# Cross-attention on one core: a fixed merged TensorE order per unit, and the small maximum one score read later

## The edit

Two strings fix the order of the 26 fills, 13 products and 17 score uses of a unit, one for plain and one for masked stages. TensorE now gives nine instead of seven score uses of the unit after the next, without the pause of two turns. In the masked stage the order of the four heads in the first pass is 2, 0, 3, 1 instead of 0, 2, 1, 3. VectorE takes a unit's small maximum after the first score read of the next unit. The local stage keeps the old order.

```diff
-PAUSE = 2
+PLAIN = "FVSFSFFVSFFSVFFSVFSFVSFFFSVFSFVFSFVSFFVSVSFFSVFFSVFSFVSF"
+HIDDEN = "FSVFSFFVFSSFVFFSFVSFFSVVFFSSVFFFSVVFSFFSVSFFSVFFSFVFSVFS"
...
-        self.turn, self.ahead = (2, 5) if self.local else (3, 7)
-        self.pause = 0 if self.local else PAUSE
-        self.tail, self.gap = (3, 2) if self.local else (16, 6)
+        self.order = "" if self.local else HIDDEN if mask else PLAIN
+        self.turn, self.ahead, self.late = (2, 5, 0) if self.local else (3, 9, 1) if mask else (3, 9, 1)
+        self.tail, self.gap = 3, 2
...
-            qt, c, i = j // (2 * HG), j // HG % 2, (0, 2, 1, 3)[j % HG]
+            qt, c, i = j // (2 * HG), j // HG % 2, (2, 0, 3, 1)[j % HG]
...
-                def unit(n, par, first=False):
-                    for k, j in r.pieces(first):
+                def unit(n, par, first=False, after_first=False):
+                    for at, (k, j) in enumerate(r.pieces(first)):
                         if j is None:
                             keep_rows(1 - par, r.slot(par, k), r.use(n, k))
                         else:
                             piece(n, par, k, j, first)
-                    keep_maxima(n, par, first)
+                        if r.late and not first and at == r.late - 1:
+                            keep_maxima(n - 1, 1 - par, after_first)
+                    if not r.late:
+                        keep_maxima(n, par, first)
...
+                def merged(n, par, prev, ahead, todo):
+                    f, p, v = 0, 0, 0
+                    for what in r.order:
+                        if what == "F":
+                            fills(n, par, f // PAIRS, f % PAIRS)
+                            f += 1
+                            if ahead is None and f == r.fills // 2:
+                                heads_out(r, range(0, NT // 2))
+                        elif what == "V":
+                            if v >= BEHIND:
+                                product(n, par, v - BEHIND)
+                            elif prev:
+                                product(n - 1, 1 - par, r.kt - BEHIND + v)
+                            v += 1
+                        else:
+                            if p < len(todo):
+                                d, k = todo[p]
+                                piece(n + d, (par + d) % 2, k, half=f % 2)
+                            elif ahead == "rest" and p == r.uses - 1:
+                                pe.wait_ge(m_ok, r.u0 + UNITS)
+                                turn(1, 1, r.use0 + UNITS * r.uses - 1)
+                            p += 1
...
                     todo = [(1, k) for k in range(r.ahead, r.uses)] if ahead else []
                     if ahead == "unit":
-                        todo += [None] * r.pause + [(2, k) for k in range(r.ahead)]
-                    elif ahead:
+                        todo += [(2, k) for k in range(r.ahead)]
+                    if r.order:
+                        merged(n, par, prev, ahead, todo)
+                        return
+                    if ahead == "rest":
                         todo += [None]
```

More of the change, by code:

```diff
@@ L1066, in unit @@
                             piece(n, par, k, j, first)
-                    keep_maxima(n, par, first)
+                        if r.late and not first and at == r.late - 1:
+                            keep_maxima(n - 1, 1 - par, after_first)
+                    if not r.late:
+                        keep_maxima(n, par, first)
                 unit(0, 0, first=True)
+                unit(1, 1, after_first=True)
                 with dve.Fori(0, UNITS // 2 - 1) as t:
-                    unit(2 * t + 1, 1)
                     unit(2 * t + 2, 0)
-                unit(UNITS - 1, 1)
+                    unit(2 * t + 3, 1)
+                if r.late:
+                    keep_maxima(UNITS - 1, 1, False)
                 keep_rows(1, 1, r.use0 + UNITS * r.uses - 1)
```

## The program it belongs to

```
x = x + tanh(g_xattn[l]) * xattn_l(layernorm(x), ctx)
    scores = einsum('bhqd,bhkd->bhqk', q, k) / sqrt(8)      # 256 x 1601 per head
    attn = softmax(scores, axis=-1)                         # layer 3: hidden keys left out first
    out = einsum('bhqk,bhkd->bhqd', attn, v); out = out @ Wo.T
x = x + tanh(g_ffn[l]) * ffn_l(layernorm(x))
```

## Baseline

| | |
|---|---|
| time, median of three | 1794.02 us (1792.88 to 1794.67) |
| profiled execution, its time / its span | 1794.01 us / 1792.3 us |
| TensorE busy | 1580.8 us (88%) |
| VectorE busy | 1338.6 us (75%) |
| ScalarE busy | 1183.6 us (66%) |
| GpSimd busy | 146.7 us (8%) |

### One profiled run, no edit

One profiled execution on the slowest core, in us unless ns is written; L12 is line 12 of the kernel. 1 busy time (PEld: TensorE's weight loads), 2 busy tenths in 40 slices (PEclk: granted clock), 3 DMA queues, 4 the chain that ended last, 5 costly groups with the idle time before them and its releaser, 6 DMA issues.

```text
span 1792.3 us, 46584 instructions
## 1 busy us (share of the span) xinstructions
PE 1580.8 (88%) x15481; PEld 643.7 (36%) x15481; DVE 1338.6 (75%) x2284; ACT 1183.6 (66%) x2209; POOL 146.7 (8%) x242
## 2 busy tenths in 40 slices
PE   5599999977776999998798699999878999999967
PEld 4322222355112222223576222222353333333345
DVE  6599999556447999993686699999447777777458
ACT  3168888832442888886596388888644676667736
POOL 5000000012000000000231000000010000000012
PEclk9789999988556999999799799999986999999979
DMA  9821122106111211211021521121151111111001
GB/s 266 264 63 52 51 62 62 49 0 193 36 35 55 63 52 51 62 43 33 25 83 37 180 63 52 51 62 43 47 185 43 46 48 41 41 41 41 24 13 36
DMA packets 90147, 120.66 MB, mean 67 GB/s; under 512 B 20823, under 2 KB 62318, under 8 KB 90062
## 3 DMA queue, kind: packets, MB, share of 16 engines
q1 hardware_dynamic: 86686, 110.63, 20.9%
q0 software_dynamic: 2432, 7.94, 1.4%
q10 hardware_dynamic: 944, 0.93, 0.2%
HBM read 85.05 MB, written 34.23 MB: 67 GB/s over the span
## 4 chain that ended last, share of the span: by engine, by line
PE 60%; DVE 16%; issue 10%; DMA 6%; SPq 4%; ACT 2%; POOL 1%; DVEq 0%; ACTq 0%; POOLq 0%
PE pv_bank L1486 19%; DVE mx L1041 12%; PE exp_ring L1474 11%; PE score_ring L1444 5%; PE exp_ring L1466 4%; DMA qp<-ms 4%; PE score_ring L1448 4%; PE score_ring L1637 3%; PE exp_ring L1471 3%; PE exp_ring L1648 3%; DMA k_d<-k2c 2%; SPq L504 1%; PE score_ring L1369 1%; PE score_ring L1550 1%; PE exp_ring L1376 1%
## 5 line engine op out<-in xcount | busy, mean ns | idle before, releaser
L815 ACT ACTIVATE early<-exp_ring 128x512 f32<-128x512 f32 (+1 forms) x1728 | 933.6, 597 | 312.2 <-PE exp_ring L1474 184.4
L1041 DVE TENSOR_REDUCE mx<-score_ring 128x2 f32<-128x802 f32 (+2 forms) x832 | 758.3, 964 | 90.4 <-PE score_ring L1448 79.0
L1486 PE MATMUL pv_bank<-early,vg 128*32 128x256 f32 (+1 forms) x6912 | 567.9, 400 | 2.2 <-issue 1.5
L1448 PE MATMUL score_ring<-kp,qp 64*128 64x400 f16 (+2 forms) x1664 | 371.8, 356 | 54.1 <-DVE mx L1041 43.4
L1474 PE MATMUL exp_ring<-qp,kp 64*128 64x512 f16 (+1 forms) x1312 | 373.3, 399 | 31.1 <-DMA qp<-ms 26.0
L1486 PEld LDWEIGHTS pv_bank<-early,vg 128*32 128x32 f32 (+1 forms) x6912 | 141.5, 109 | 233.1 <-issue 129.7
L1474 PEld LDWEIGHTS exp_ring<-qp,kp 64*128 64x128 f16 (+1 forms) x1312 | 92.1, 95 | 333.4 <-ACT early L815 241.6
L1448 PEld LDWEIGHTS score_ring<-kp,qp 64*128 64x128 f16 x1664 | 85.8, 95 | 178.8 <-DVE mx L1041 153.4
L1444 PE MATMUL score_ring<-kp,qp 64*64 64x400 f16 (+1 forms) x1024 | 126.1, 352 | 11.6 <-DVE mx L1034 7.0
L1466 PE MATMUL exp_ring<-qp,kp 64*64 64x512 f16 x832 | 116.9, 398 | 0.2 <-ACT early L815 0.2
L1471 PE MATMUL exp_ring<-ctxT,mask_eye 64*64 64x512 f16 x800 | 111.5, 378 | 0.0
(11 more groups left out here) (242 smaller groups left out, 1335.1 us busy)
## 6 DMA issues: line engine op xcount, KB each, us to landing
kp<-k_d SPq DMA_DIRECT2D x128, 400.2 KB
k_d<-k1c SPq DMA_DIRECT2D x32, 400.2 KB, 6.4
qp<-q_d SPq DMA_DIRECT2D x640, 12.0 KB
ctxT<-ctxT_d SPq DMA_DIRECT2D x12, 800.5 KB, 6.2
k_d<-k2c SPq DMA_DIRECT2D x16, 400.2 KB, 6.9
k_d<-v_loc POOLq DMA_DIRECT2D x12, 400.2 KB, 9.0
ctxT_d<-ctxT SPq DMA_DIRECT2D x4, 800.5 KB, 6.0
o_all<-in_ctx SPq DMA_DIRECT2D x4, 768.0 KB
```

What stands on the lines that cost most here:

```text
L815: act.activation(pt[g][0:rows_, 2 * h:2 * h + 2, :], bank[0:rows_, :].rearrange("p (i q) -> p i q", q=S), ACT.Exp).then_inc(exped, 1)
L1041: dve.tensor_reduce(dst, src, AX.X, ALU.max).then_inc(score_free, 1)
L1448: ins = pe.matmul(pa[slot][:, z, 0:w], qp1[par][rows_, i, qt * P:qt * P + P], kp1[par][rows_, at:at + w], start=True, stop=True)
L1486: ins = pe.matmul(po[R * j:R * j + R, 0:S], vg[par][0:rows_, s, j, :], pt[g][0:rows_, j, :], start=(s == 0), stop=(s == r.kt - 1))
```

## Timing with the edit

Run time went down by 2.6%.

The kernel after takes 1747.21 us (median of four runs, 1745.81 to 1748.62) against 1794.24 us for the kernel before beside it. The ratio is 0.9739, with a 95% interval of 0.9722 to 0.9756. The profiled execution has a span of 1746.9 us, 45.4 us less than before.

What follows compares the result with a forecast made beforehand. VectorE was taken as nearest to the bound in plain stages, TensorE as the bound in the masked one. From 1794 us, 32 us (plain) and 23 us (masked) come off, giving 1739 us, range 1705 to 1775 us.

Steps and rivals of the forecast that it cites:

- 32 us from the plain stages: Three plain attention stages: 0.7 of VectorE's 1.2 us idle a unit comes back, over 45 steady units, 32 us.
- 23 us from the masked one: Masked attention stage: 1.5 of the 5.5 us between TensorE's period and VectorE's work come back, over 15 units, 23 us.
- The claim that the plain stages are held by VectorE and by small stands around it: Plain stages: VectorE nearest to the bound, working 15.24 of 16.46 us a unit; 0.7 of 1.2 us idle comes back.
- looking nine reads ahead covers the maxima's DMA: Plain stages: maxima leave about two reads of 0.99 us earlier, covering their DMA wait of 5.4 us in ten units.
- The late small maximum: Plain stages: VectorE takes the maximum one read later, so the next scores are written under it; no separate size given.
- the mechanism: Masked stage: TensorE works off its own queue; the order and swapped heads put scores beside other-half fills, 1.5 us a unit.
- The strongest way to the other side: Score placed before its bank is free: TensorE stands, ScalarE starves, 60 units lose 0.3 us each, 1812 us; slower 0.07.

## Afterwards

### Why the prediction was right

The prediction said 1739 us, with 32 us from the plain stages and 23 us from the masked one. The kernel took 1747.21 us, inside its range of 1705 to 1775 us.

**The claim that the plain stages are held by VectorE and by small stands around it was right, and its size was too low.** The prediction took a plain unit of 16.46 us, 15.24 us of VectorE work and 1.2 us idle, and expected 0.7 us back. The change brought 1.13 us back: the unit now takes 15.32 us, with VectorE busy 192.80 of 199.13 us. In the three plain stages that is 44.1 us in 39 steady units. VectorE's idle time fell from 1.11 to 0.49 us a unit, by 0.62 us and so nearly as forecast. The other 0.51 us came out of its busy time, which the prediction took as fixed. A single score read takes 988 ns, but in an unbroken run eight of them take 7.28 us, 0.91 us each, since one overlaps the next. So idle time alone undercounts what a stand costs: the same 235 instructions of 13 units kept VectorE busy for 199.47 us before and for 192.80 us after. The timeline row of VectorE in the kernel after:

```profile
191.79 7.28 DVE L1044 TENSOR_REDUCE mx<-score_ring 128x2 f32<-128x802 f32 x8
```

**The main cause of the faster kernel is the order of TensorE's work, and it gives its full gain only together with the rest.** With an even order of the same fills, products and scores, and everything else of the change kept, the kernel took 1791.93 us, about the 1794 us of before. With the new order and the new heads, but with the old look-ahead of seven and the maximum at its old place, it took 1775.85 us, against 1797.92 us of the kernel before beside it. The prediction gave the plain gain to look-ahead and the late maximum and named the order as a cause only in the masked stage. In the plain stages the chosen order is worth 0.81 us of the 1.13 when it is taken away from the whole, and 0.44 us (16.45 to 16.01 us) when it is put in without look-ahead and late maximum.

**That looking nine reads ahead covers the maxima's DMA was right, and that it is worth something by itself was wrong.** With seven ahead and everything else of the change, the fills wait 10.5 us in ten units for that DMA and the kernel takes 1785.41 us. But nine ahead put into the old order gave 1798.14 us, against 1795.85 us of the kernel before beside it: the DMA wait of 5.4 us in ten units went, and the fills stood 5.1 us more for ScalarE instead.

**The late small maximum has no fixed sign.** The prediction counted it as a help. With nine ahead it saves 0.26 us a plain unit (the kernel with it undone took 1759.5 us). With seven ahead in the new order it costs 0.27 us (16.28 against 16.01 us), and put alone into the kernel before it costs 0.46 us a unit, 1816.81 us in all, because the maxima leave one read later and TensorE waits 1.0 us a unit for them instead of 0.54. The look-ahead is what pays for it.

**In the masked stage the mechanism was right and the size close.** The prediction said that TensorE works off its own queue there, that neighbours on the same half of its rows can't overlap, and that 1.5 us a unit come back. It was 1.67 us, from 21.14 to 19.47 us, 21.7 us in 13 units. The match of halves is shown by three runs. The old order of heads alone makes the unit 21.61 us, ten uses ahead alone (which moves each score by one place) 21.36 us, and both together, which swap the halves back, 19.76 us. Of the 16 scores of a unit, 16 have a neighbour on the other half in the kernel after and in the last of the three, and 9 and 8 in the first two. The Trainium skill says in "TensorE: Matmul & The Clock Gate", section "The mechanism", that matmuls keep strict order and that a weight load overlaps running matmuls only when its row group differs. The traces agree in part. A score on the other half starts 0.07 us after the first pair of the fill before it (1509.47 against 1509.40 us), and one on the same half 0.22 us after the fill's last pair (1505.40 against 1505.18 us), which makes the stretch from one product to the next 1.89 us instead of 1.55. But the weights of that second score load from 1505.18 us on, beside the fill's matmuls of the same half, so here the matmul waits and not the load. And the first score's pair starts before the fill's last pair (1509.62 us), though it stands behind it in the queue and its weights were loaded later (1509.44 against 1509.41 us). The measurement decides: at this place order is kept within a half of the rows, and not across the halves.

**What the prediction left out is the tail, without which the kernel would have come out below 1739 us and not above.** It counted 15 steady units a stage and took the ends as they were. Only 13 units a stage are steady, and they gave 65.7 us. The four tails took 15.6 us of it back, 2.8 to 5.4 us each, and the starts and the work between the stages 4.7 us. The cause is one place in the new order: the last unit's maxima are turned at the 17th score place, at the end of the unit before. TensorE stands for some 2.6 us and is then granted 1.2 GHz, a clock of 0.50, from 330 to 334 us, so that a product takes 1.01 us and not 0.57. With nothing changed but that turn, moved to the 12th place, the kernel took 1726.45 us and the granted clock in the tail went from 0.85 to 1.00. That the two sizes, too small a steady gain and no tail, nearly cancel is luck.

**The strongest way to the other side** was a string that makes TensorE stand for banks and so starves ScalarE, at 0.3 us a unit. In the shape it was given it did not occur. In 160 us of the first plain stage TensorE's weight loads do wait longer for a score bank (30.9 us against 22.4), but ScalarE waits less for fills (11.5 us against 18.3). A string that costs time exists all the same: with the strings moved against their scores by one place, the masked unit is 21.36 us and above the old 21.14 us, although the kernel as a whole, with its better plain stages and tails, is still faster than before.

### What to carry to other kernels

A fixed merged order is worth as much as its fit: which score stands beside which fill, and where the turned maxima fall, belong together. Here one more score use ahead, or the old order of heads, took back all that the masked stage had gained. A step that frees one engine but sends a transfer later needs look-ahead first, so try such parts together as well as alone. When an order is written as a string for the steady unit, look at the last unit separately: here one late instruction there cost 19 to 21 us of 1747.

### What the runs showed of the hardware

Matmuls on different halves of TensorE's rows did not keep the order of the queue: a score's first two matmuls started at 1509.47 us, and a fill's pair that stands ahead of them at 1509.62 us. With the old heads, where the score reads the same half as the fill, its matmuls started 0.22 us after the fill's last pair (1505.40 and 1505.18 us).

The start of the masked stage goes with the TensorE clock that is granted there, and not only with the code. The first 20 us of that stage in the kernel before, by engine, with a granted clock of 0.53:

```profile
1340.60:1360.60 20.00, 18.92 (x164) 7.86 (x164) 13.92 (x29) 8.18 (x15) 0.97 (x2) 0.53 0.26 88
```

The same 20 us of the kernel with the small maximum back at the end of its unit, with a granted clock of 0.92:

```profile
1323.20:1343.20 20.00, 15.92 (x182) 6.88 (x182) 18.43 (x39) 8.18 (x15) 1.00 (x2) 0.92 0.37 128
```

VectorE is busy 18.43 us there instead of 13.92, and the start of the stage, to its third value copy, takes 49.12 us and not 53.0. The kernel after had the low clock (0.52 over its first 20 us) and 54.18 us. In the 20 us ahead of the stage the granted clock was 1.00 in all 14 kernels. The three with a granted clock of 0.92 in these 20 us (small maximum at the end of its unit, seven ahead, even order) took 46.9 to 50.1 us for this start, and the eleven with 0.52 to 0.57 took 52.6 to 56.9 us. Why the clock is high at that place in some kernels wasn't settled, and a difference of some 5 us in a single total should not be read as the edit's; the steady period is the safer number.
